# One order of VectorE's work in a fused attention and expert kernel: scan, query product, key-value product, expert chunk

## The chip, the cores and the metric

The kernel is one program for one core of a Trainium2 chip. The metric is device time in microseconds (us), the median of several executions. TensorE (PE in the profile) multiplies matrices, VectorE (DVE), ScalarE (ACT) and GpSimd (POOL) work on rows of up to 128 partitions, and SyncE (SP) only starts transfers. Each engine has its own instruction stream and goes through it in order; streams wait for one another through semaphores.

## The reference

For x of 32 sequences of 256 tokens with 128 features, the layer is x + attention(xn) + experts(xn), where xn is x normalised over its features. Cut to what matters here:

```
q, k, v = silu(xn @ Wq.T), silu(xn @ Wk.T), silu(xn @ Wv.T)    # 16 heads of 8
f = log_sigmoid(xn @ Wf.T)                                     # per head
k = k / max(norm(k per head), 1e-12)
S_t = exp(f_t) * S_(t-1) + k_t v_t^T ;  o_t = q_t S_t          # a scan over 256 tokens
o = o * sigmoid(xn @ Wg1.T @ Wg2.T)
attention = layernorm(o) * ln_w @ Wo.T
experts = sum over the 2 chosen of 8: w_e * ((xn@W0_e + b0_e) * silu(xn@W1_e + b1_e)) @ W2_e + b2_e
```

## The kernel before

**Front part.** It normalises x, makes the projections' split operands, routes every token to two of the eight experts, and builds a table that sorts the routed tokens into blocks of 512 slots, each block of one expert. The keys and their inverse norms are written to DRAM.

**Main part.** It walks over 16 units of 512 tokens (two sequences each). Beside each unit u the engines do two expert blocks, 2u and 2u+1. When the units are over, only blocks are left. A step for unit u has eight positions, v = 0 to 7. Positions 0 to 3 hold the four chunks (c = 0 to 3, 128 hidden features each) of block 2u, and 4 to 7 those of block 2u+1. Position v also belongs to value feature v of the unit.

**VectorE's work at a position**, by function: `scan` (line 1086) runs the recurrence for feature v out of the PSUM bank `kv_ps`, and writes one of two `state` buffers; `kv_product` (line 1077) multiplies the values of feature v+1 by the keys into `kv_ps`; `query_state` (line 1095) multiplies `state` of feature v-1 by the queries; `block_part` does the expert chunk of the position before: `hide` (line 1057) multiplies (h + bias) by the gated half, and at c = 3 `xs_low_part` (line 1049) comes ahead of it. Rarer work: `norm_keys` (line 1069), two memsets in `reset_decay` (line 1064), `gate_o` (line 1103), `statistics_o` and `means_o` (lines 1110 and 1118), `inverse_std_o` (line 1125).

**The waits that matter here.** Before `scan` of feature v stand waits for its `kv_product`, for `query_state` of feature v-2, which has read the same `state` buffer, and at v = 0 for the memsets:

```
wait(dve, qs_ready, at - 1)        # in scan: query_state(v-2) has finished
wait(dve, state_ready, at)         # in kv_product(v+1): scan(v) has finished
dve.wait_ge(gated_ready, n + 1)    # in hide: ScalarE's gated half
```

**The other engines.** TensorE does per position `up` (three products into `g_ps` for the gated half, three into one of two `h_ps` banks; lines 1191 to 1193). At c = 1 the second half of the preceding block comes first: `down` (lines 1339 and 1341), which waits for that block's last `hide`. Behind `up` at c = 1 stands `turn_slots` (line 1318), which turns the gathered rows of the next block; at v = 5 it is followed by `turn_outputs` (line 1370), whose result `statistics_o` reads. TensorE also projects the next unit and collects `query_state` over heads. ScalarE makes the gated half (`gate`, line 733), with Silu, scales the block's rows, and at v = 1 writes the attention rows of unit u-2 (`attn`, line 790). GpSimd's stream per step is: two gathers (line 569), the attention rows of unit u-2 added to the output (line 593), two gathers, a wait until that addition has landed, four scatters (line 585), four gathers, four scatters. Each scatter group waits until the earlier one has landed. SyncE loads expert weights, keys and values one step ahead; a value buffer v is loaded again once `kv_product` v of the unit has read it.

Of the kernel before, what the change touches and what calls it, by code (L numbers as in the profile page):

```python
# [35 lines left out]
HD = D // H  # L36
# [30 lines left out]
def build(nc, x, w_proj, wg1, wg2t, wot, ln_w, gate_b, w0, w1, w2, biases, b2,  # L67
# [11 lines left out]
    with ExitStack() as ctx:  # L79
# [253 lines left out]
        def wait(eng, semaphore, value):  # L333

            if not (isinstance(value, int) and value <= 0):
                eng.wait_ge(semaphore, value)  # L336

        def stand_apart(eng):


            eng.sem_inc(stood, 1)  # L341

        def exists(u):
            return not isinstance(u, int) or 0 <= u < UNITS
# [19 lines left out]
        def misc_at(u, item):  # L364

            if item == MISC_TURN or item == MISC_WO:
                return MISC * u + MISC + 4 + item
            if isinstance(u, int) and u == 0:
                return (0, 1, 2, None, 3)[item]
            return MISC * u - 2 + item  # L370
# [481 lines left out]
        def _(dve):  # L852
# [194 lines left out]
            def xs_low_part(b, q):  # L1047
                dve.wait_ge(xs_hi_ready, b + 1)
                dve.tensor_tensor(xs_lo[:, q], t_ps[:, :], xs_hi[:, q].bitcast(F32), sub).then_inc(xs_ready, 1)

            def hide(b, q, c):
                n = HC * b + c
                if c == 0:
                    wait(dve, down_done, b - 1)
                dve.wait_ge(gated_ready, n + 1)
                dve.wait_ge(h_done, n + 1)
                dve.scalar_tensor_tensor(out=hidden[:, q, c], in0=h_ps[c][:, :], scalar=bias_cur[:, q, c:c + 1],  # L1057
                                         in1=gated[:, c % 2], op0=add, op1=mul).then_inc(hidden_ready, 1)

            def reset_decay(u, par):  # L1060

                dve.wait_ge(decay_ready, u + 1)
                for s in range(UNIT // SEQ):
                    dve.memset(decay[:, par, SEQ * s:SEQ * s + 1], 0.0).then_inc(decay_reset, 1)  # L1064

            def norm_keys(u, par, k):

                dve.wait_ge(k_in[par], 32 * (k + 1))
                dve.tensor_tensor(k_cur[:, par], k_cur[:, par], inv_cur[:, par], mul).then_inc(kn_ready, 1)

            def kv_product(u, par, v):
                at = HD * u + v
                if v == 0:
                    dve.wait_ge(kn_ready, u + 1)
                dve.wait_ge(v_in[v], 16 * u + 16)
                wait(dve, state_ready, at)
                dve.tensor_tensor(kv_ps[:, :], v_wide[:, v], k_cur[:, par], mul).then_inc(kv_ready, 1)  # L1077

            def scan(u, par, v):

                at = HD * u + v
                if v == 0:
                    dve.wait_ge(decay_reset, 2 * u + 2)
                dve.wait_ge(kv_ready, at + 1)
                wait(dve, qs_ready, at - 1)
                dve.tensor_tensor_scan(state[:, v % 2], decay[:, par], kv_ps[:, :], 0.0, mul, add  # L1086
                                       ).then_inc(state_ready, 1)

            def query_state(u, par, v):
                at = HD * u + v  # L1090
                dve.wait_ge(state_ready, at + 1)
                if v == 0:
                    dve.wait_ge(misc_read, misc_at(u, MISC_Q) + 1)
                wait(dve, collected, at - 7)
                dve.tensor_tensor(q_state[:, v], state[:, v % 2], q_s[:, par], mul).then_inc(qs_ready, 1)  # L1095

            def gate_o(u, par):
                dve.wait_ge(collected, HD * u + HD)
                dve.wait_ge(misc_read, misc_at(u, MISC_G) + 1)
                if exists(u - 1):  # L1100
                    dve.wait_ge(misc_done, misc_at(u - 1, MISC_WO) + 1)

                dve.scalar_tensor_tensor(out=o_s[:], in0=gate_t[:, par], scalar=1.0, in1=o_ps[:, :],
                                         op0=add, op1=mul).then_inc(o_ready, 1)

            def statistics_o(u):
                dve.wait_ge(misc_done, misc_at(u, MISC_TURN) + 1)
                wait(dve, var_ready, u)
                for j in range(UT):
                    ins = dve.bn_stats(bn_o[:, j], misc_ps[:, D * j:D * j + D])  # L1110
                ins.then_inc(misc_read, 1)

            def means_o(u):
                dve.wait_ge(misc_read, misc_at(u, MISC_TURN) + 1)
                wait(dve, std_o_ready, u)
                stand_apart(dve)
                for j in range(UT):
                    ins = dve.bn_aggr(mv_o[:, j], bn_o[:, j])
                ins.then_inc(var_ready, 1)

            def inverse_std_o(u):
                dve.wait_ge(std_o_ready, u + 1)
                if exists(u - 1):
                    dve.wait_ge(misc_read, misc_at(u - 1, MISC_WO) + 1)
                dve.reciprocal(rstd_o[:], std_o[:]).then_inc(rstd_o_ready, 1)

            def block_part(b, q, c, first):

                if c == 3:
                    xs_low_part(b + 1, 1 - q)  # L1130
                if c > 0:
                    hide(b, q, c - 1)
                elif not first:
                    hide(b - 1, 1 - q, HC - 1)

            def bias_here(u, q):
                dve.wait_ge(w2_in[q], 48 * u + 48)

            def step(u, par, k, first, full, more):
                for v in range(HD):  # L1140
                    q, c = v // HC, v % HC
                    if v == 7 and more:
                        norm_keys(u + 1, 1 - par, k + par)
                    if full:
                        scan(u, par, v)
                    if c == 1:
                        bias_here(u, q)
                    block_part(2 * u + q, q, c, first and q == 0)
                    if full:
                        if v + 1 < HD:  # L1150
                            kv_product(u, par, v + 1)
                        elif more:
                            kv_product(u + 1, 1 - par, 0)
                    if v == 0 and not first:
                        query_state(u - 1, 1 - par, HD - 1)
                    if v > 0 and full:
                        query_state(u, par, v - 1)
                    if not first:
                        if v == 3:
                            gate_o(u - 1, 1 - par)  # L1160
                        if v == 6:
                            statistics_o(u - 1)
                            means_o(u - 1)
                    if v == 0 and exists(u - 2):
                        inverse_std_o(u - 2)
                    if v == 7 and more:
                        reset_decay(u + 1, 1 - par)

            dve.wait_ge(front_over, 1)
            norm_keys(0, 0, 0)  # L1170
# [1 line left out]
            xs_low_part(0, 0)  # L1172
            kv_product(0, 0, 0)
            pairs_in_steps(dve, step)
            step(UNITS, 0, UNITS // 2, False, False, False)
            inverse_std_o(UNITS - 1)
            pairs = all_pairs(dve)
# [319 lines left out]
```

## Time and profile before

| What | Value |
|---|---|
| time, median of 3 runs | 746.49 us (741.68 to 750.7) |
| the profiled execution's own time | 747.09 us |
| its span, first to last instruction | 745.4 us |
| mean granted TensorE clock | 0.922 of full speed |
| first and last scan of the main part | 172.8 and 654.0 us |

The profile is of one execution. A busy share is the part of the span in which an engine worked on an instruction that computes or issues; waits are listed by what ended them. An instruction's start may lie before the end of the one ahead of it, as the ends overlap, so what one costs on a full engine is the distance from its start to the next start.

### The profile page before, as it was taken

What the parts mean: (1) busy time and instruction counts of PE and PEld (TensorE: products, weight loads), DVE (VectorE), ACT (ScalarE), POOL (GpSimd) and SP (SyncE); (2) the same over time, 40 slices, a digit from 0 to 9 for tenths busy, and PEclk for the clock granted to TensorE, in tenths of its full rate; (3) what the DMA queues carried; (4) which work ended last, traced back from release to release, by engine and by line L of the source; (5) the groups of instructions that cost most, each with busy time, mean ns of one, the idle gap of its engine ahead of it and who ended that gap; (6) DMA issues with size and microseconds to landing.
All of it is one profiled execution on the core that took longest, in us unless ns stands there. A gap on an engine that the chain in (4) does not pass through costs nothing. (4 is left out here: it accounts for less than half of the span.)

```text
span 745.4 us, 12902 instructions
## 1 busy us (share of the span) xinstructions
PE 603.3 (81%) x3363; PEld 449.9 (60%) x3364; DVE 606.9 (81%) x1094; ACT 353.0 (47%) x794; POOL 453.9 (61%) x344
## 2 busy tenths in 40 slices
PE   1568676765899989989889998999899899887940
PEld 0356223334677777877678676777686677666830
DVE  6997888858698989889998998999999899943210
ACT  1224557762334555445644555446545464355320
POOL 0761000042377777777777877777777787686784
PEclk9987879877899999999999999999999999999985
DMA  9898365157869799797997997989979879656633
GB/s 271 292 316 291 115 202 152 43 158 220 275 164 272 191 219 248 175 270 196 221 277 158 272 233 179 275 187 235 267 181 278 212 185 290 129 112 159 142 45 31
DMA packets 102909, 151.55 MB, mean 203 GB/s; under 512 B 16738, under 2 KB 62932, under 8 KB 96980
## 3 DMA queue, kind: packets, MB, share of 16 engines
q1 hardware_dynamic: 64212, 118.45, 51.8%
q0 software_dynamic: 34048, 24.24, 22.6%
q10 hardware_dynamic: 4608, 8.39, 3.1%
q8 instruction: 16, 0.26, 0.1%
q14 instruction: 25, 0.20, 0.1%
HBM read 115.10 MB, written 40.13 MB: 208 GB/s over the span
## 5 line engine op out<-in xcount | busy, mean ns | idle before, releaser
L585 POOL DMA_INDIRECT out_rows<-y_rows,tokens_out x144 | 238.0, 1653 | 85.3 <-issue 38.7
L569 POOL DMA_INDIRECT slot_rows<-xn_dram,tokens_in x152 | 162.8, 1071 | 161.7 <-issue 140.7
L733 ACT ACTIVATE gated<-psum,bias_cur 128x512 f32<-128x512 f32 x144 | 99.1, 688 | 241.7 <-PE psum L1193 231.1
L1086 DVE TENSOR_TENSOR_SCAN state<-decay,psum 128x512 f32<-128x512 f32 x128 | 155.9, 1218 | 10.2 <-DVE decay L1064 2.5
L1341 PE MATMUL psum<-w_cur,hidden 128*128 128x128 f32 x1152 | 159.7, 294 | 0.0
L1341 PEld LDWEIGHTS psum<-w_cur,hidden 128*128 128x128 f32 x1152 | 150.7, 204 | 0.2
L1057 DVE SCALAR_TENSOR_TENSOR hidden<-psum,bias_cur,gated 128x512 f32<-128x512 f32 x144 | 106.1, 737 | 51.1 <-ACT gated L733 43.8
L1191 PE MATMUL psum<-xs_hi,w_cur 128*128 128x512 f32 x288 | 126.7, 440 | 17.3 <-issue 10.4
L1192 PE MATMUL psum<-xs_lo,w_cur 128*128 128x512 f32 x288 | 115.5, 401 | 0.0
L1193 PE MATMUL psum<-xs_hi,w_cur 128*128 128x512 f32 x288 | 115.2, 400 | 0.0
L1191 PEld LDWEIGHTS psum<-xs_hi,w_cur 128*128 128x128 f32 x288 | 55.1, 191 | 65.5 <-issue 44.4
L1077 DVE TENSOR_TENSOR psum<-v_wide,k_cur 128x512 f32<-128x512 f32 x128 | 88.2, 689 | 2.5 <-DMA v_wide<-v_dram 2.4
L1095 DVE TENSOR_TENSOR q_state<-state,q_s 128x512 f32<-128x512 f32 x128 | 87.6, 684 | 0.0
L1339 PE MATMUL psum<-b_cur,pick 128*128 128x128 f32 x144 | 46.0, 320 | 26.3 <-DVE hidden L1057 26.3
L1193 PEld LDWEIGHTS psum<-xs_hi,w_cur 128*128 128x128 f32 x288 | 55.2, 192 | 13.6
L1192 PEld LDWEIGHTS psum<-xs_lo,w_cur 128*128 128x128 f32 x288 | 55.5, 193 | 7.8
L1339 PEld LDWEIGHTS psum<-b_cur,pick 128*128 128x128 f32 x144 | 29.3, 204 | 38.2 <-DVE hidden L1057 20.8
L1191 PE MATMUL psum<-x_hi,proj_hi 128*128 128x512 f32 (+1 forms) x96 | 46.5, 484 | 4.1 <-SPq L473 1.7
L742 ACT ACTIVATE y_rows<-psum,weight_cur 128x128 f32<-128x128 f32 x144 | 40.7, 372 | 5.3 <-PE psum L1341 5.3
L1225 PE MATMUL psum<-ident,xn_all 128*128 128x128 f32 x64 | 15.9, 396 | 32.7 <-DVE xn_all L880 32.7
L1192 PE MATMUL psum<-x_lo,proj_hi 128*128 128x512 f32 (+1 forms) x96 | 42.1, 438 | 0.0
L1193 PE MATMUL psum<-x_hi,proj_lo 128*128 128x512 f32 (+1 forms) x96 | 41.8, 435 | 0.0
(150 smaller groups left out, 798.1 us busy)
## 6 DMA issues: line engine op xcount, KB each, us to landing
w_cur<-w_dram SPq DMA_DIRECT2D x37, 1024.0 KB
v_wide<-v_dram SPq DMA_DIRECT2D x128, 256.0 KB, 5.6
w_cur<-in_w SPq DMA_DIRECT2D x37, 256.0 KB
w_dram<-w_cur SPq DMA_DIRECT2D x8, 1024.0 KB, 4.9
xn_dram<-xn_all SPq DMA_DIRECT2D x16, 272.0 KB, 5.0
xn_all<-in_x SPq DMA_DIRECT2D x16, 256.0 KB, 5.2
w_raw<-in_w SPq DMA_DIRECT2D x16, 256.0 KB, 5.4
out_rows<-in_x SPq DMA_DIRECT2D x8, 512.0 KB, 8.7
```

Of the source, the lines that this page charges most:

```text
L569: pool.indirect_dma_start(slot_rows[:, q, s], None, xn_dram, bass.IndirectOffsetOnAxis(tokens_in[:, q, s:s + 1], 0)).then_inc(rows_in[q], 16)
L585: pool.indirect_dma_start(out, bass.IndirectOffsetOnAxis(tokens_out[:, q, s:s + 1], 0), y_rows[:, q, s], None, compute_op=ALU.add).then_in ...
L733: act.activation(gated[:, c % 2], g_ps[c][:, :], ACT.Silu, bias=bias_cur[:, q, HC + c:HC + c + 1]).then_inc(gated_ready, 1)
L1057: dve.scalar_tensor_tensor(out=hidden[:, q, c], in0=h_ps[c][:, :], scalar=bias_cur[:, q, c:c + 1], in1=gated[:, c % 2], op0=add, op1=mul). ...
L1077: dve.tensor_tensor(kv_ps[:, :], v_wide[:, v], k_cur[:, par], mul).then_inc(kv_ready, 1)
L1086: dve.tensor_tensor_scan(state[:, v % 2], decay[:, par], kv_ps[:, :], 0.0, mul, add).then_inc(state_ready, 1)
L1095: dve.tensor_tensor(q_state[:, v], state[:, v % 2], q_s[:, par], mul).then_inc(qs_ready, 1)
L1191: pe.matmul(out_ps, w_h, x_h, start=True, stop=False)
L1192: pe.matmul(out_ps, w_h, x_l, start=False, stop=False)
L1193: return pe.matmul(out_ps, w_l, x_h, start=False, stop=True)
L1339: pe.matmul(rows_ps, pick2[:], b2_cur[:, q], start=True, stop=False)
L1341: ins = pe.matmul(rows_ps, hidden[:, q, c, P * s:P * s + P], w2_cur[:, q, c], start=False, stop=(c == HC - 1))
```

## The change

Inside VectorE's `step`, and nowhere else, the order of calls is another. At each position it is now: `scan` of v, `query_state` of v-1, `kv_product` of v+1, then the bias wait and `block_part` with `hide`. `norm_keys` for the next unit goes from the head of position 7 to position 6, between `statistics_o` and `means_o`. `reset_decay` goes from the end of position 7 to just behind its scan. No instruction is added or removed, and all waits stay with their functions.

```diff
                 for v in range(HD):
                     q, c = v // HC, v % HC
-                    if v == 7 and more:
-                        norm_keys(u + 1, 1 - par, k + par)
                     if full:
                         scan(u, par, v)
-                    if c == 1:
-                        bias_here(u, q)
-                    block_part(2 * u + q, q, c, first and q == 0)
+                    if v == 7 and more:
+                        reset_decay(u + 1, 1 - par)
+                    if v == 0 and not first:
+                        query_state(u - 1, 1 - par, HD - 1)
+                    if v > 0 and full:
+                        query_state(u, par, v - 1)
                     if full:
                         if v + 1 < HD:
                             kv_product(u, par, v + 1)
                         elif more:
                             kv_product(u + 1, 1 - par, 0)
-                    if v == 0 and not first:
-                        query_state(u - 1, 1 - par, HD - 1)
-                    if v > 0 and full:
-                        query_state(u, par, v - 1)
+                    if c == 1:
+                        bias_here(u, q)
+                    block_part(2 * u + q, q, c, first and q == 0)
                     if not first:
                         if v == 3:
                             gate_o(u - 1, 1 - par)
                         if v == 6:
                             statistics_o(u - 1)
-                            means_o(u - 1)
+                    if v == 6 and more:
+                        norm_keys(u + 1, 1 - par, k + par)
+                    if v == 6 and not first:
+                        means_o(u - 1)
                     if v == 0 and exists(u - 2):
                         inverse_std_o(u - 2)
-                    if v == 7 and more:
-                        reset_decay(u + 1, 1 - par)
```

## Rows read from the trace of the kernel before

**Rows 1.** Page, part 1: busy us, share of the span, instructions.

```profile
PE 603.3 (81%) x3363; PEld 449.9 (60%) x3364; DVE 606.9 (81%) x1094; ACT 353.0 (47%) x794; POOL 453.9 (61%) x344
```

**Rows 2.** Busy us (count) by stretch: PE, PEld, DVE, ACT, POOL; PEclk, DMA share, GB/s.

```profile
480.00:510.00 30.00, 27.58 (x168) 21.44 (x168) 28.70 (x49) 15.89 (x38) 23.82 (x18) 1.00 0.94 231
...
656.00:745.00 89.00, 53.41 (x319) 43.14 (x317) 18.92 (x35) 28.11 (x70) 62.40 (x47) 0.83 0.50 101
```

**Rows 3.** Instruction groups on GpSimd, 399.6 to 642.7 us: busy, mean ns, idle before.

```profile
L585 POOL DMA_INDIRECT out_rows<-y_rows,tokens_out x64 | 106.7, 1668 | 34.5 <-issue 17.2 <-DMA out_rows<-attn 14.6 <-DMA out_rows<-y_rows,tokens_out 2.7
L569 POOL DMA_INDIRECT slot_rows<-xn_dram,tokens_in x65 | 71.8, 1104 | 19.8 <-issue 19.5 <-ACT attn L790 0.3
L593 POOL DMA_DIRECT2D out_rows<-attn x8 | 11.6, 1451 | 0.0
```

**Rows 4.** Timeline of GpSimd: start us, duration us, idle before in brackets.

```profile
231.12 1.62 POOL L585 DMA_INDIRECT out_rows<-y_rows,tokens_out  x1 [1.31 <-ACT tokens_out L745]
...
244.33 1.41 POOL L593 DMA_DIRECT2D out_rows<-attn  x1 [3.17 <-ACT attn L790]
...
275.15 1.41 POOL L593 DMA_DIRECT2D out_rows<-attn  x1 [1.27 <-ACT attn L790]
...
306.73 1.44 POOL L593 DMA_DIRECT2D out_rows<-attn  x1 [1.99 <-issue]
...
642.75 1.45 POOL L593 DMA_DIRECT2D out_rows<-attn  x1
```

**Rows 5.** Timeline of VectorE over one unit, from 417 to 449 us.

```profile
417.88 1.22 DVE L1086 TENSOR_TENSOR_SCAN state<-decay,psum 128x512 f32<-128x512 f32 x1 [0.25 <-DVE decay L1064]
419.01 0.72 DVE L1057 SCALAR_TENSOR_TENSOR hidden<-psum,bias_cur,gated 128x512 f32<-128x512 f32 x1
...
423.45 0.68 DVE L1095 TENSOR_TENSOR q_state<-state,q_s 128x512 f32<-128x512 f32 x1
424.24 1.22 DVE L1086 TENSOR_TENSOR_SCAN state<-decay,psum 128x512 f32<-128x512 f32 x1
425.59 0.75 DVE L1057 SCALAR_TENSOR_TENSOR hidden<-psum,bias_cur,gated 128x512 f32<-128x512 f32 x1
...
439.86 0.75 DVE L1057 SCALAR_TENSOR_TENSOR hidden<-psum,bias_cur,gated 128x512 f32<-128x512 f32 x1 [0.50 <-ACT gated L733]
...
442.80 0.38 DVE L1118 BATCH_NORM_AGGREGATE mv_o<-bn_o 128x2 f32<-128x6 f32 x4 [0.19 <-DVE bn_o L1110]
443.09 0.66 DVE L1069 TENSOR_TENSOR k_cur<-k_cur,inv_cur 128x512 f32<-128x512 f32 x1
443.67 1.21 DVE L1086 TENSOR_TENSOR_SCAN state<-decay,psum 128x512 f32<-128x512 f32 x1
...
448.72 0.72 DVE L1057 SCALAR_TENSOR_TENSOR hidden<-psum,bias_cur,gated 128x512 f32<-128x512 f32 x1
```

**Rows 6.** Timeline of TensorE: starts of the down products, and their waits.

```profile
235.27 0.33 PE L1339 MATMUL psum<-b_cur,pick 128*128 128x128 f32 x1 [1.73 <-DVE hidden L1057]
...
419.79 0.33 PE L1339 MATMUL psum<-b_cur,pick 128*128 128x128 f32 x1 [1.20 <-DVE hidden L1057]
...
434.17 0.22 PE L1339 MATMUL psum<-b_cur,pick 128*128 128x128 f32 x1
...
510.20 0.32 PE L1339 MATMUL psum<-b_cur,pick 128*128 128x128 f32 x1 [1.42 <-DVE hidden L1057]
```

**Rows 7.** The stretch at half clock after the first of these waits, by engine.

```profile
236.00:239.40 3.40, 3.40 (x18) 3.40 (x18) 3.39 (x6) 0.00 (x0) 2.79 (x3) 0.51 1.06 321
```

**Rows 8.** Timeline of VectorE behind that stretch.

```profile
242.69 0.75 DVE L1057 SCALAR_TENSOR_TENSOR hidden<-psum,bias_cur,gated 128x512 f32<-128x512 f32 x1 [1.79 <-ACT gated L733]
```

**Rows 9.** Timeline of TensorE: the longest wait for gathered rows among the units.

```profile
592.50 0.66 PE L1318 MATMUL psum<-ident,slot_rows 128*128 128x128 f32 x4 [2.86 <-DMA slot_rows<-xn_dram,tokens_in]
```

**Rows 10.** Timeline of VectorE behind that wait.

```profile
593.63 0.89 DVE L1110 BATCH_NORM_STATS2 bn_o<-psum 128x6 f32<-128x128 f32 x4 [1.94 <-PE psum L1370]
```

**Rows 11.** Page, part 5: value products over the whole run.

```profile
L1077 DVE TENSOR_TENSOR psum<-v_wide,k_cur 128x512 f32<-128x512 f32 x128 | 88.2, 689 | 2.5 <-DMA v_wide<-v_dram 2.4
```

## The prediction

> **What bounds the kernel now.** I read the shares of busy time first, as a question and not as an answer: VectorE and TensorE both stand at 81%, GpSimd at 61% [rows 1]. In the stretch of the units VectorE works 28.70 of 30 us, TensorE 27.58, while after the last unit VectorE has little left (18.92 of 89 us) and GpSimd works on for 62.40 [rows 2]. So the edit can only act while units run, from the first scan at 172.8 us to the last at 654.0, and what it wins there must still come out of an end that GpSimd sets.
>
> The second view is the groups of instructions on GpSimd, with what ended its idle time. From 399.6 to 642.7 us, 243.1 us, its busy time is 106.7 + 71.8 + 11.6 = 190.1 and its idle time 34.5 + 19.8 = 54.3, which together fill the stretch. Of the idle time 36.7 us are "issue", its own start of the next descriptor job, and 17.3 us landings of its own transfers. Only 0.3 us wait for another engine [rows 3]. From 400 us on GpSimd is full, at 243.1 / 8 = 30.4 us a unit. Over all fourteen issues of attention rows inside the units the period is (642.75 - 244.33) / 13 = 30.65 us. Ahead of 400 us GpSimd does wait for the others: 1.31 us at 231.12, 3.17 at 244.33, 1.27 at 275.15, 1.99 at 306.73, and later ones add no more than 0.3 in sum beyond the 0.30 us that every issue costs [rows 4].
>
> The third view is the timeline of VectorE and of TensorE's down products: it gives the other loop, as long as GpSimd's. In the unit from 419.01 to 448.72 us (29.71 us between the hides that release `down`) VectorE has few gaps [rows 5].
>
> **The change, part by part.**
>
> Query before hide. In the old order `scan` of v comes straight behind `query_state` of v-2, whose end it waits for: start to start 424.24 - 423.45 = 0.79 us, where the same scan behind `norm_keys`, on which it doesn't wait, follows after 443.67 - 443.09 = 0.58 [rows 5]. In the new order the key-value product and `hide` stand between, so the wait of about 0.2 us is over before the scan's turn. It was exposed ahead of four scans a unit (v = 2, 3, 5, 6). At v = 1 the reciprocal fills it now and is paid openly afterwards, which is even; at 4 and 7 other work stands between. That is 4 x 0.2 = 0.8 us of VectorE's stream. `kv_product` still waits for the end of the scan, now with the query product between them, as it had `hide` between before: no new gap.
>
> A rule of the Trainium skill speaks against this: "VectorE: DVE Perf Modes", section "The DRAIN you can't avoid", says that a semaphore after each operation costs VectorE nothing beyond the drain it pays anyway, and it would make this term zero. The 0.79 beside 0.58 us in the trace says otherwise for this pair.
>
> Are these 0.8 us on the path? The hide at 419.01 releases `down` at 419.79, TensorE comes to the next `down` at 434.17 (14.38 us later, and there waits for nobody), and the `gated` half behind it arrives for the hide at 439.86, where VectorE already sits idle 0.50 us [rows 5, 6]. So the stretch from 419.01 to 439.86, 20.85 us, is TensorE's and ScalarE's, and all four gaps lie inside it. VectorE would be early by 0.8 us more and wait for it at the gated halves. I take 0 for it, with 0.8 us a unit as the other end.
>
> Keys between statistics and means: the 0.19 us that the aggregation waits for the statistics is filled [rows 5]. Memsets behind the scan of 7: the 0.25 us before the next unit's scan goes [rows 5]. Both lie between 439.86 and 448.72 us, where VectorE is what `down` waits for (1.20 us at 419.79, 1.73 at 235.27) [rows 5, 6]. So this half shrinks from 8.86 to 8.42 us: 0.44 a unit, really on that loop.
>
> What moves and could cost. `hide` now has the query and value products ahead of it in its position; in steady state that is a shift of phase, as the sum from hide to hide is unchanged. A late value load would now also hold `hide`, and `down` behind it, but the 128 value products waited for loads 2.4 us in all [rows 11]. `norm_keys` one position earlier waits for a load started a whole step earlier, and queued behind it are the means and the scan of 7; I cost it at nothing, between 0 and the 0.66 us the operation takes. No DMA is issued by any moved call. On SyncE's queue the reloads of values and keys are freed some 0.65 us sooner; on GpSimd's nothing is passed.
>
> The clock. Behind the wait of 1.73 us at 235.27, TensorE was granted 0.51 of full speed (the lower level, 1.2 GHz) from 236.0 to 239.4 us [rows 6, 7], and the next gated half came so late that VectorE idled 1.79 us instead of 0.50 or less [rows 5, 8]. In the units TensorE waits sixteen times at this place. Of the seven waits of 1.73 us or more six had the half clock behind them; of the eight of 1.42 us or less none had [rows 6], nor had the one of 1.68 us. Less 0.44 us the waits that are now 1.73 to 2.00 become 1.3 to 1.55, between those groups and nearer the lower. I take it that most of these drops go, at about 1.4 us each, and keep "all stay" as the other end.
>
> **The sum.** TensorE's and VectorE's loop becomes 29.71 - 0.44 = 29.3 us or a little less, without the drops. GpSimd needs 30.4. So the loop stops being last early on, and the gain is what GpSimd's waits for it hold. These are, less 0.30 us each, 1.0 + 2.9 + 1.0 + 1.7, and 0.2 later: 6.8 us [rows 4]. The loop must have gained as much by then. At 244.33 it has 0.25 (first unit, without statistics) + 0.44 + 1.4 (the drop at 236) = 2.1; at 275.15 it would have 3.9, but GpSimd gives back 2.1 + 1.0 = 3.1; at 306.73, 3.1 + 1.7 = 4.8; with the rest 5.0. From there on the period is GpSimd's. The same bytes then pass in a slightly shorter time, with the DMA engines at 0.94 in that stretch [rows 2], and GpSimd waits for landings in each unit. I take off 0.5 us for that. Own time of the execution 747.09 - 4.5 = 742.6 us. That execution lies 0.6 us above the median of the three, which is nothing beside their spread of 9 us, so 742.6 us stands as the time to be measured.
>
> The stall doesn't vanish, it moves: late are next the gathered rows, at `turn_slots` of position 5, where TensorE should wait about 30.4 - 29.3 = 1.1 us in every unit. Already before it waits up to 2.86 us there [rows 9].
>
> **The rivals.**
>
> The drops of the clock stay. Then GpSimd gets only 0.7, 1.15 and 1.6 us at its three waits, and 1.9 us with the rest: 745.2 us. For it speaks that the shortened waits still reach 1.5 us.
>
> GpSimd is no bound by itself. Its jobs may take long only because VectorE and the transfers stand in phase with them. Then the unit shrinks from 30.65 to 29.3 us or, with the 0.8 us as well, 28.5: 14 x 1.35 = 19 us, 728 us. Against it: GpSimd's stretch in rows 3 is full without any wait for another engine.
>
> The gaps aren't waits but a start cost of the scan behind a product, and stay. Then 747 us. The 0.58 us behind `norm_keys` speaks against it; and the change would do little of what it says.
>
> Slower: the cushion ahead of the statistics is gone. Before, value and query product (1.2 us) lay between `hide` of position 6 and the statistics, which need TensorE's `turn_outputs`, which needs the gathered rows. At 592.50 the rows were 2.86 us late and VectorE lost only 1.94 of it [rows 9, 10]. In the new order all of the lateness stands in front of the statistics, and the 1.2 us of products come behind it, ahead of the hide that frees `down`. From late rows to that hide the way grows by 1.2 - 0.44 = 0.76 us a unit. It decides if rows are late by more than the loop's slack of 1.1 us against GpSimd in most units, as the way through `down` and the scatter then holds GpSimd too: 14 x 0.76 = 10.6 us, less the 1.9 us that stay: 755.8 us. Against it: GpSimd waited 0.3 us for other engines in eight units [rows 3], so it has slack towards them.
>
> **How the numbers follow.** Chances: forecast 0.53; drops stay 0.14; GpSimd no bound 0.14; gaps stay 0.06; slower 0.13. The forecast's own bounds run from 740.3 (all 6.8 us) to 745; if GpSimd also loses some of its 17.3 us of landing waits, to 735. The range leaves out most of the two outer rivals: 734 to 752 us. About 1%, 7.5 us, is what a measurement of this kernel can tell from no change. Faster than 739 us: the third case and a part of the first, 0.25. Slower than 754: 0.12. Within: 0.63.
>
> **What would show it.** In the changed kernel's trace: scans start 0.6 to 0.65 us behind the instruction ahead of them, with no idle before them from memsets; the aggregation has none behind the keys. VectorE's hides at positions 2 and 6 show more idle time released by ScalarE's gated half, the sign that the first half didn't shrink. GpSimd's waits at the first three attention issues shrink to the issue cost, and its period stays at 30.2 to 30.5 us. TensorE's waits for gathered rows grow to about 1 us in each unit. The half clock is rarer from 236 to 460 us. The forecast is wrong if GpSimd's period falls to 29.5 us or less without its own jobs changing, or if GpSimd waits for ScalarE late in the units.

## The result, and the profile after

The changed kernel takes 751.7 us (median of 20 runs, 746.68 to 759.23), the kernel before 742.48 us in the same series (20 runs, 736.52 to 756.19). The ratio is 1.0129, 95% interval 1.010 to 1.0158. So the change makes the kernel 1.3% slower. The forecast was 742.6 us, 4.5 us under the 747.09 us of the profiled execution. All ratios here leave out the runs that were over 1.5% slower than the fastest of their kernel, so they can differ from the ratio of the two medians by some tenths of a percent.

The profiled execution of the changed kernel took 750.14 us (span 748.4), only 3.05 us more than that of the kernel before. Most of the loss is hidden there by the front part, which the edit doesn't touch and which ended 8.3 us sooner in this execution (first scan at 164.5 us, before at 172.8). From the first scan to the last it is 490.7 us, against 481.2 before:

```profile
L1086 DVE TENSOR_TENSOR_SCAN state<-decay,psum x128: 1181/1210/1221, 164.5 to 655.2; 128x512 f32<-128x512 f32 x128
```

First part 1 of its page, and its busy time by stretch (columns as in [rows 2]):

```profile
PE 595.6 (80%) x3363; PEld 442.6 (59%) x3364; DVE 597.6 (80%) x1094; ACT 353.6 (47%) x794; POOL 462.5 (62%) x344
```

```profile
480.00:510.00 30.00, 27.09 (x168) 21.23 (x168) 27.47 (x47) 15.94 (x37) 23.27 (x18) 1.00 0.90 218
655.00:748.00 93.00, 56.52 (x332) 46.10 (x331) 21.41 (x41) 30.62 (x77) 64.97 (x49) 0.85 0.49 98
```

VectorE's busy time fell by 9 us, GpSimd's rose by 9 us, with the same instructions on each. The groups on GpSimd, changed kernel, 396.0 to 644.7 us, answer to [rows 3]:

```profile
L585 POOL DMA_INDIRECT out_rows<-y_rows,tokens_out x64 | 110.4, 1725 | 37.6 <-DMA out_rows<-attn 14.5 <-issue 13.1 <-DMA out_rows<-y_rows,tokens_out 7.9
L569 POOL DMA_INDIRECT slot_rows<-xn_dram,tokens_in x65 | 70.5, 1085 | 19.8 <-issue 19.5 <-DMA out_rows<-y_rows,tokens_out 0.3
L593 POOL DMA_DIRECT2D out_rows<-attn x8 | 11.6, 1449 | 0.0
```

The eight periods of that stretch now take 248.7 us instead of 243.1, and nothing in them waits for another engine (seven of the 0.30 us that each issue costs carry ScalarE's name). Scatters run 1725 ns instead of 1668, and the landings they wait for rose from 17.3 to 22.7 us. Over all thirteen periods, first the kernel before and then the changed one:

```profile
L585 POOL DMA_INDIRECT out_rows<-y_rows,tokens_out x104 | 173.3, 1667 | 56.1 <-issue 27.7 <-DMA out_rows<-attn 20.3 <-DMA out_rows<-y_rows,tokens_out 8.1
...
L593 POOL DMA_DIRECT2D out_rows<-attn x13 | 18.7, 1438 | 7.3 <-ACT attn L790 4.4 <-issue 2.9
```

```profile
L585 POOL DMA_INDIRECT out_rows<-y_rows,tokens_out x104 | 179.6, 1727 | 64.2 <-issue 22.4 <-DMA out_rows<-attn 22.1 <-DMA out_rows<-y_rows,tokens_out 17.7
...
L593 POOL DMA_DIRECT2D out_rows<-attn x13 | 18.8, 1447 | 0.5 <-issue 0.5
```

Of the 7.3 us of waits ahead of the attention rows 0.5 are left, as forecast. But 3.17 of the 7.3 lie ahead of the first issue, and this win doesn't show in the time: that issue comes 73.4 us behind the first scan, before it was 71.6. In the thirteen periods behind it the attention rows' waits give 3.6 us back and the gathers 2.5 (112.0 us for 104 of them, 114.5 before). Against that stand 6.3 us more of scatter time and 8.1 us more of idle time ahead of scatters, in which landings grew by 11.4 and "issue" shrank by 5.3. That is nearly the whole 8.5 us by which the thirteen periods grew. The period from one issue of attention rows to the next rose from 30.65 to (644.76 - 237.89) / 13 = 31.30 us:

```profile
237.89 1.45 POOL L593 DMA_DIRECT2D out_rows<-attn  x1
...
644.76 1.45 POOL L593 DMA_DIRECT2D out_rows<-attn  x1
```

What ended TensorE's and VectorE's waits between 200 and 655 us (total us, times, longest), changed kernel:

```profile
DVE bn_o L1110 <- PE psum L1371: 28.5, 12, 4.4
...
PE psum L1319 <- DMA slot_rows<-xn_dram,tokens_in: 25.6, 13, 3.9
...
DVE hidden L1057 <- ACT gated L733: 17.5, 30, 1.0
PE psum L1340 <- DVE hidden L1057: 14.7, 12, 1.6
```

The same view of the kernel before:

```profile
PE psum L1339 <- DVE hidden L1057: 23.1, 16, 2.0
...
PE psum L1318 <- DMA slot_rows<-xn_dram,tokens_in: 6.5, 6, 2.9
...
DVE bn_o L1110 <- PE psum L1370: 2.5, 2, 1.9
```

So in the changed kernel the gathered rows are late in almost every unit. They hold `turn_slots` and behind it `turn_outputs`, for which VectorE's statistics wait.

### The profile page after: what moved, and what is told of

The parts are those of the page before. It is cut to its first block and busy times, and to the rows that moved or that the text cites. A ratio compares the mean times of both kernels' runs of the same rounds, so it can differ in the third digit from the quotient of the medians.

```text
span 748.4 us, 12902 instructions
## 1 busy us (share of the span) xinstructions
PE 595.6 (80%) x3363; PEld 442.6 (59%) x3364; DVE 597.6 (80%) x1094; ACT 353.6 (47%) x794; POOL 462.5 (62%) x344
## 5 line engine op out<-in xcount | busy, mean ns | idle before, releaser
L585 POOL DMA_INDIRECT out_rows<-y_rows,tokens_out x144 | 248.6, 1726 | 95.5 <-DMA out_rows<-attn 34.0
L569 POOL DMA_INDIRECT slot_rows<-xn_dram,tokens_in x152 | 160.6, 1056 | 156.0 <-issue 136.6
L1342 PE MATMUL psum<-w_cur,hidden 128*128 128x128 f32 x1152 | 150.4, 284 | 0.0
L1342 PEld LDWEIGHTS psum<-w_cur,hidden 128*128 128x128 f32 x1152 | 142.2, 194 | 0.3
L1192 PE MATMUL psum<-xs_hi,w_cur 128*128 128x512 f32 x288 | 128.9, 447 | 13.4 <-issue 7.8
L1194 PE MATMUL psum<-xs_hi,w_cur 128*128 128x512 f32 x288 | 116.4, 404 | 0.0
L1192 PEld LDWEIGHTS psum<-xs_hi,w_cur 128*128 128x128 f32 x288 | 56.4, 196 | 65.8 <-issue 44.5
L1194 PEld LDWEIGHTS psum<-xs_hi,w_cur 128*128 128x128 f32 x288 | 56.0, 195 | 13.9
L1340 PE MATMUL psum<-b_cur,pick 128*128 128x128 f32 x144 | 43.3, 301 | 18.9 <-DVE hidden L1057 18.9
L1319 PE MATMUL psum<-ident,slot_rows 128*128 128x128 f32 x148 | 24.7, 292 | 32.7 <-DMA slot_rows<-xn_dram,tokens_in 32.7
L1340 PEld LDWEIGHTS psum<-b_cur,pick 128*128 128x128 f32 x144 | 27.8, 193 | 28.5 <-DVE hidden L1057 14.7
L716 ACT ACTIVATE xs_hi<-psum 128x512 fp32r<-128x512 f32 x37 | 22.4, 606 | 46.3 <-PE psum L1319 46.3
L1319 PEld LDWEIGHTS psum<-ident,slot_rows 128*128 128x128 f32 x148 | 18.2, 148 | 42.7 <-DMA slot_rows<-xn_dram,tokens_in 40.0
```

Of the source, the lines that this page charges most:

```text
L569: pool.indirect_dma_start(slot_rows[:, q, s], None, xn_dram, bass.IndirectOffsetOnAxis(tokens_in[:, q, s:s + 1], 0)).then_inc(rows_in[q], 16)
L585: pool.indirect_dma_start(out, bass.IndirectOffsetOnAxis(tokens_out[:, q, s:s + 1], 0), y_rows[:, q, s], None, compute_op=ALU.add).then_in ...
L1192: pe.matmul(out_ps, w_h, x_h, start=True, stop=False)
L1194: return pe.matmul(out_ps, w_l, x_h, start=False, stop=True)
L1340: pe.matmul(rows_ps, pick2[:], b2_cur[:, q], start=True, stop=False)
L1342: ins = pe.matmul(rows_ps, hidden[:, q, c, P * s:P * s + P], w2_cur[:, q, c], start=False, stop=(c == HC - 1))
```

## The experiments

All ratios are to the kernel before, run beside it on the same chip; a number behind a ratio is its 95% interval. The series ran on different chips, so one experiment is compared with another, or with the changed kernel, only through these ratios. Edits are shown shortened to the calls that move.

### Which part of the change costs

```diff
 scan of v                         # e1_products
+query_state of v-1
+kv_product of v+1
 block_part (hide)
-kv_product of v+1
-query_state of v-1
```

> Only the products' place is changed (scan, query product, value product, then hide); keys at the head of position 7 and memsets at its end, as before. Theory cushion (what costs is that value and query product no longer lie between the hide of position 6 and the statistics, so late gathered rows hold VectorE in full): it shows here alone, ratio 1.010 to 1.020, and VectorE's statistics wait for TensorE's turned outputs over 20 us in all. Theory traffic (once VectorE's loop is short, GpSimd alone sets the period and its own jobs and landings get longer, 16.7 us in the units of the changed kernel): this edit takes nothing from the half that was on the path, so little of it shows, ratio 0.997 to 1.005.

Measured: 754.9 us, ratio 1.0106 (1.0052 to 1.016). The new place of the products alone costs nearly all of it. The theory called traffic missed by this number; VectorE's statistics waited 30.8 us, as the cushion theory says, which the fourth experiment takes up.

```diff
-                    if v == 7 and more:            # e2_keys: to behind statistics_o
-                        norm_keys(u + 1, 1 - par, k + par)
+                    if v == 6 and more:
+                        norm_keys(u + 1, 1 - par, k + par)
```

> Only the keys' normalisation is moved, from the head of position 7 to between statistics and means. It fills 0.19 us a unit and moves nothing else: both theories 0.995 to 1.003. By traffic it is a part of the shortening and could cost 0.2 to 0.4% of the loss; by cushion it costs nothing.

Measured: ratio 1.0001 (0.9957 to 1.0045).

```diff
                         scan(u, par, v)            # e3_reset
+                    if v == 7 and more:
+                        reset_decay(u + 1, 1 - par)
```

> Only the two memsets are moved behind the scan of position 7. It takes 0.25 us a unit from the half that was on the path. Traffic: with the loop shorter the period is GpSimd's earlier and its landings grow, 1.000 to 1.006. Cushion: no loss, 0.994 to 1.000.

Measured: ratio 1.002 (0.998 to 1.0059). Neither small move costs or gives anything that can be told, though each takes its gap away.

```diff
                         scan(u, par, v)            # e4_cushion, on the changed kernel
+                    if v == 6:
+                        block_part(2 * u + q, q, c, first and q == 0)
                     ... query_state, kv_product ...
-                    block_part(2 * u + q, q, c, first and q == 0)
+                    if v != 6:
+                        block_part(2 * u + q, q, c, first and q == 0)
```

> The changed kernel with one thing taken back: at position 6 the hide stands directly behind the scan again and the two products between it and the statistics. Cushion: the loss goes, 0.993 to 1.002. Traffic: the loop is as short as in the changed kernel and the loss stays, 1.008 to 1.015.

Measured: ratio 1.0132 (1.0079 to 1.0184). The statistics waited 12.1 us in all instead of 28.5, and the loss stayed. The prediction's slower rival, the lost cushion, isn't the cause.

### What changed on GpSimd

In all traces with the attention rows and the queries as they are, nearly all lengthening of GpSimd's jobs follows one rule. Taken from the two engines' timelines between 240 and 645 us, against a usual length of 1.58 us for a scatter and 1.0 for a gather: of 1008 jobs that started while VectorE ran a query product, a value product or the keys' normalisation, 715 were longer by over 0.1 us; of 1890 that started at another time, 22. One of the longest, changed kernel: GpSimd's timeline, and then VectorE's over the same stretch.

```profile
571.97 2.64 POOL L585 DMA_INDIRECT out_rows<-y_rows,tokens_out  x1 [0.30 <-issue]
574.91 1.56 POOL L585 DMA_INDIRECT out_rows<-y_rows,tokens_out  x1 [0.30 <-ACT attn L790]
```

```profile
571.87 0.67 DVE L1095 TENSOR_TENSOR q_state<-state,q_s 128x512 f32<-128x512 f32 x1
572.46 0.70 DVE L1077 TENSOR_TENSOR psum<-v_wide,k_cur 128x512 f32<-128x512 f32 x1
573.72 0.75 DVE L1057 SCALAR_TENSOR_TENSOR hidden<-psum,bias_cur,gated 128x512 f32<-128x512 f32 x1 [0.57 <-ACT gated L733]
574.39 1.21 DVE L1086 TENSOR_TENSOR_SCAN state<-decay,psum 128x512 f32<-128x512 f32 x1
```

The job that starts under the query product takes 1.06 us more than 1.58, nearly what is left of both products (571.97 to 573.16 is 1.19). Not every job is held so long: of 26 that started with the second product following directly, ten were held into it, the others through the first alone. The next one starts under the scan and takes 1.56. The three operations named have both inputs in SBUF; scan and hide have one in PSUM. So the next kernels kept the work and moved or parted the two products.

```diff
 scan of v                         # e9_split, on the changed kernel
 query_state of v-1
+block_part (hide)
 kv_product of v+1
-block_part (hide)
```

> The changed kernel with the hide between query and value product: scan, query, hide, value. The theory now is GpSimd's jobs: in the traces so far every scatter or gather job of over 0.1 us more than its usual length started while VectorE ran a query or value product or the keys' normalisation, which are the operations with both inputs in SBUF, and the longest (2.5 to 2.6 us for 1.6) started under the query product with the value product right behind it. Split apart, a job can be held by one product only: longest scatter 2.1 us, mean 1.64 to 1.68 us against 1.73, ratio 0.993 to 1.003. Rival, the hide's place: that the hide stands later behind the scan is what costs, through down and the loads that hang on it: 1.004 to 1.012.

Measured: 741.3 us against 745.9, ratio 0.9942 (0.9905 to 0.998). One call moved turns the loss into a gain. In its profiled execution (747.86 us, well above that median) the scatters ran 1615 ns on the mean, and no job was longer than usual by over 0.6 us. The idle time ahead of them is 70.8 us, more than in either kernel above:

```profile
L585 POOL DMA_INDIRECT out_rows<-y_rows,tokens_out x104 | 167.9, 1615 | 70.8 <-DMA out_rows<-attn 28.7 <-issue 26.3 <-DMA out_rows<-y_rows,tokens_out 14.9
```

```diff
 scan of v, block_part (hide)      # e10_swap, on the kernel before
+query_state of v-1
 kv_product of v+1
-query_state of v-1
```

> The kernel before with only the two products swapped: scan, hide, query, value. Theory jobs: the pair is as long as before and no hide can wait right behind it, so scatter mean 1.64 to 1.70 us and ratio 0.997 to 1.005. Rival, that the query product ahead of the value product is itself what lengthens the jobs: mean 1.72 us or more and 1.006 to 1.015. Rival, the hide's place: 0.997 to 1.003.

Measured: 750.6 us, ratio 1.0104 (1.0038 to 1.017). The swap alone costs about 1% (the two medians differ by 0.6%). Theory jobs missed by this ratio. It lies where the first rival puts it, but the lengthening that this rival names isn't there: the scatter mean is 1645 ns. The gathers ran longer, 1135 ns against 1101 before, and all jobs together were lengthened by 20.4 us, against 19.4 before. The idle time ahead of the scatters grew instead, from 56.1 to 64.4 us.

```diff
-                pool.dma_start(one(out_units, u), attn[:, par], accum_op=ALU.add).then_inc(attn_out, 16)
+                pool.sem_inc(attn_out, 16)         # e7 on the kernel before, e8 on the changed one
```

> The kernel before without the addition of the attention rows to the output (that part of the result is left out; the semaphore is raised by GpSimd instead). GpSimd has 3 to 4 us less in each unit, 27 us instead of 30.4, and two landings less at the end. If GpSimd sets the period, the unit falls to the other loop's 29.4 us and the end is shorter: ratio 0.945 to 0.970. If it doesn't, only the end is shorter: 0.980 to 0.990.

> The changed kernel without the addition of the attention rows (same part left out). With GpSimd relieved the shorter loop can show: the unit falls to 29.0 us and this is 0.5 to 1.0% faster than the kernel before without the addition, ratio 0.940 to 0.965. If the changed order is slower in VectorE's and TensorE's own loop, it stays 1% slower than that one.

Measured: 731.1 us, ratio 0.9822 (0.9768 to 0.9875), and 709.4 us, ratio 0.9545 (0.9495 to 0.9595). With GpSimd relieved, the changed order is 3% faster than the old one. The first number is my miss: in the old order the unit doesn't fall to 29.4 us. It stays at 30.58, where it was 30.65, and TensorE falls to half clock in ten of the units, behind its waits for `hide`. So in the kernel before VectorE's and TensorE's loop, with these drops, was as long as GpSimd's. Starts of `down` and TensorE's waits for `hide`, first without the addition in the old order, then in the new one:

```profile
231.19 0.33 PE L1339 MATMUL psum<-b_cur,pick 128*128 128x128 f32 x1 [0.88 <-DVE hidden L1057]
...
537.15 0.33 PE L1339 MATMUL psum<-b_cur,pick 128*128 128x128 f32 x1 [1.90 <-DVE hidden L1057]
...
628.73 0.33 PE L1339 MATMUL psum<-b_cur,pick 128*128 128x128 f32 x1 [1.78 <-DVE hidden L1057]
```

```profile
227.32 0.33 PE L1340 MATMUL psum<-b_cur,pick 128*128 128x128 f32 x1 [1.45 <-DVE hidden L1057]
...
545.09 0.32 PE L1340 MATMUL psum<-b_cur,pick 128*128 128x128 f32 x1 [1.56 <-DVE hidden L1057]
...
602.92 0.33 PE L1340 MATMUL psum<-b_cur,pick 128*128 128x128 f32 x1 [1.51 <-DVE hidden L1057]
```

Apart from the first row the wait shrinks by about 0.4 us (1.8 to 2.0 us in the old order, mostly 1.45 to 1.57 in the new one), as forecast. The unit is (628.73 - 231.19) / 13 = 30.58 us in the old order and (602.92 - 227.32) / 13 = 28.89 in the new one. The granted clock from 200 to 620 us, again old and new:

```profile
200.00:620.00 420.00, 391.03 (x2323) 311.99 (x2325) 388.34 (x640) 215.80 (x501) 300.68 (x222) 0.96 0.84 214
```

```profile
200.00:620.00 420.00, 394.29 (x2443) 313.18 (x2442) 402.29 (x680) 227.83 (x530) 333.08 (x232) 1.00 0.86 225
```

### Both inputs in SBUF, or the touching of the two

```diff
-                dve.tensor_tensor(q_state[:, v], state[:, v % 2], q_s[:, par], mul).then_inc(qs_ready, 1)
+                dve.tensor_tensor(q_state[:, v], state[:, v % 2], kv_ps[:, :], mul).then_inc(qs_ready, 1)
                 wait(dve, state_ready, at)          # in kv_product
+                wait(dve, qs_ready, at - 1)         # e11_query_psum: both edits; e13_control: this one alone
```

> The changed kernel, but the query product takes its second factor from PSUM (the value product's bank) and not from SBUF, so it has one input in SBUF; the multiplication by the queries is left out of the result. The value product has one more wait, on the query product ahead of it. Theory jobs: GpSimd's jobs no longer get longer when they start under the query product (none over 0.1 us there), only under the value product; scatter and gather lengthening falls from 1.8 us a unit to 0.6 to 0.9, and the time is 0.8 to 1.8% under that of the control. If two inputs in SBUF have nothing to do with it, both are equal.

> Control of the run before it: the changed kernel with the queries from SBUF as they are, and only the added wait of the value product on the query product, some 0.2 us a position. Theory jobs: lengthening under the query product stays, 1.3 to 1.9 us a unit, ratio 1.005 to 1.018.

Measured: 743.4 us, ratio 0.994 (0.9904 to 0.9977), and 746.2 us, ratio 0.9955 (0.9919 to 0.9991). In e11_query_psum 43 jobs started under the query product and none was longer than usual by over 0.05 us. One pair of rows, GpSimd and then VectorE:

```profile
406.73 1.55 POOL L585 DMA_INDIRECT out_rows<-y_rows,tokens_out  x1 [0.30 <-issue]
```

```profile
406.69 0.66 DVE L1096 TENSOR_TENSOR q_state<-state,psum 128x512 f32<-128x512 f32 x1
```

In its control 38 jobs started there and were longer by 0.28 us on the mean. In all, the jobs were lengthened by 7.1 us here and by 19.9 us in the control. So it is the second input in SBUF that holds GpSimd's job. The Trainium skill has this rule ("SBUF — State Buffer", section "Who interferes with whom": a VectorE instruction with two SBUF inputs contends with a GpSimd instruction that reads SBUF), and the trace agrees.

But the forecast of 0.8 to 1.8% missed: the two ratios lie inside each other's intervals, so 12.8 us less lengthening bought no time that can be told.

The control is the surprise. I expected it to stay slow, and by the ratios it is 1.7% faster than the changed kernel by one added wait, which costs VectorE 0.2 us at every position. The wait parts the two products, here by 0.79 us from start to start instead of the 0.59 above:

```profile
480.53 0.67 DVE L1096 TENSOR_TENSOR q_state<-state,q_s 128x512 f32<-128x512 f32 x1
481.32 0.70 DVE L1078 TENSOR_TENSOR psum<-v_wide,k_cur 128x512 f32<-128x512 f32 x1
```

No job in it is longer by over 0.6 us; in the changed kernel seven are, by up to 1.14. The longest scatter falls to this:

```profile
469.16 2.14 POOL L585 DMA_INDIRECT out_rows<-y_rows,tokens_out  x1 [1.69 <-DMA out_rows<-attn]
```

The wait does a second thing. Between 200 and 655 us TensorE waits for no gathered rows any more (25.6 us in the changed kernel), but again for `hide`, as in the kernel before:

```profile
PE psum L1341 <- DVE hidden L1057: 27.7, 21, 2.0
```

So with the wait VectorE's longer stream holds TensorE in every unit, and it is no longer GpSimd alone that sets the period. It is the same in e11_query_psum (29.1 us for `hide`, 1.5 for gathered rows). In e9_split it isn't: there TensorE waits 21.9 us for gathered rows, as in the changed kernel. And the profiled execution of the control took 752.03 us, 490.4 from the first scan to the last, so this trace doesn't show the gain of the medians.

Is it the touching in general, or the swapped order? The same wait was put into the old order and into the swapped one:

```diff
                 wait(dve, collected, at - 7)        # e14_gap_before, in query_state
+                wait(dve, kv_ready, min(at + 3, 128))
```

> The kernel before with one added wait: the query product waits for the end of the value product ahead of it, some 0.2 us a position, so the two products with both inputs in SBUF no longer run one into the other. VectorE's own loop gets longer by it. Theory jobs: also in the old order no GpSimd job is lengthened by over 0.6 us, and the ratio is 0.992 to 1.002 though VectorE has 1.6 us more in each unit. If VectorE's loop is what counts in the old order, 1.005 to 1.03.

Measured: ratio 1.0022 (0.9987 to 1.0057). The query product starts 0.73 us behind the value product instead of 0.60, so VectorE has some 1.0 us more in each unit, not 1.6, and the kernel isn't measurably slower. The jobs were lengthened by 16.3 us instead of 19.4. Whether VectorE's time costs nothing, or costs what the shorter jobs give, this doesn't tell.

```diff
 e10_swap, and in kv_product:                        # e16_swap_gap
+                wait(dve, qs_ready, at - 1)
```

> The kernel before with the products swapped (which measured 1.0104), and the value product waiting for the end of the query product ahead of it. If the touching pair is the cause there too, 0.993 to 1.003 and no job lengthened by over 0.6 us. If the swapped order costs by something else, it stays at 1.006 or more.

Measured: ratio 1.0015 (0.998 to 1.005), where the swap without the wait was 1.0104; the two intervals overlap a little. Here too TensorE waits for no gathered rows, and 39.3 us for `hide`. Jobs longer by over 0.6 us: six in the kernel before, e2_keys and e10_swap, seven to nine in the changed kernel, e1_products and e4_cushion, none in any of the kernels with the wait or with the hide between the products. But there is also none in e3_reset (1.002), where the products touch as in the kernel before.

### The landings at the unit's border

```diff
-                if more:
-                    load_keys(u + 1, 1 - par)
                 for q in range(2):
                     next_block(2 * u + q, q)
+                    if more and q == 0:
+                        load_keys(u + 1, 1 - par)
```

> The changed kernel with SyncE's load of the next keys and inverse norms (two transfers of 256 KB) started behind the first block's loads and not at the head of the step, so out of the stretch where the transfer engines are full at the unit's border. If landings that are late through this burst are what the changed kernel lost, GpSimd's waits for landings fall from 2.5 to under 2 us a unit and the ratio is 0.998 to 1.006; if its jobs' length is what it lost, the ratio stays at 1.008 to 1.015.

> The version with the hide between the products (0.994 of the kernel before), with the same later load of the keys. If both terms are real and add up, 0.985 to 0.992; if the load's place is nothing, 0.990 to 0.998.

> The changed kernel with the wait between the products and the later load of the keys. The load's place gave 0.6 to 0.8% in two orders (1.0129 to 1.0049, 0.9942 to 0.9885); if the terms add, 0.986 to 0.993.

Measured: 1.0049 (1.0006 to 1.0091) for e6_keysload_after, 0.9885 (0.9834 to 0.9936; 740.1 us against 747.9) for e12_split_keysload and 1.0053 (1.0012 to 1.0094) for e17_gap_keysload. e12_split_keysload is the fastest version, 1.2% under the kernel before. But the term doesn't add: the later load gives 0.8% in the changed order, seems to give 0.6% in the split one (the intervals overlap), and costs 1% in the order with the wait, where I expected 0.986 to 0.993. It isn't explained.

These three also say more on the products. With the later load, the hide between them still gives 1.6% (e12 against e6). The wait between them gives nothing (e17 against e6), though it ends all the long jobs: e6_keysload_after has 19 of over 0.6 us, more than the changed kernel's seven, and 31.0 us of lengthening in all, and is yet the faster of the two by its ratio; e17_gap_keysload has no such job and 20.1 us.

## Why the prediction was wrong

**The number.** The forecast of 742.6 us equals the later median of the kernel before by chance: it was reckoned from an execution of 747.09 us, 4.6 above that median. As a ratio it was 0.994. The measured 751.7 us fall within the stated 734 to 752 us, but just so, by the width of the range, and the change went the other way than forecast; nothing of the reasoning is borne out by it. (The chances were reckoned for 739 and 754, not for the two ends of the range.)

**The bound.** Right for the changed kernel: GpSimd waits for no other engine in the last eight periods, its period is 31.3 us, and with less work for it the unit falls to 28.89 us (e8). For the kernel before it was half of the truth: with GpSimd relieved the unit stayed at 30.58 us (e7), as the other loop with its drops of the clock was as long.

**VectorE's gaps and the loop.** Right in kind. The gaps are gone, the first half of the unit didn't shrink (VectorE idles 0.5 to 0.7 us at the hides of positions 2 and 6), and TensorE's wait ahead of `down` is 0.4 us shorter. The loop alone is 28.89 us, where I had 29.3 or a little less. The rule of the Trainium skill that the prediction names ("VectorE: DVE Perf Modes", section "The DRAIN you can't avoid": a semaphore after each operation costs nothing extra, measured there on copies) didn't hold for these operations: in e13_control one wait moves the value product from 0.59 to 0.79 us behind the query product.

**The clock.** Half right. Without GpSimd's limit the drops do vanish (0.96 to 1.00). In the changed kernel they didn't get rarer, seven in the units instead of six. None stands behind a wait for `hide` any more, as forecast. They moved with the stall: the waits for gathered rows at `turn_slots` are now 2.0 us on the mean, where I had 1.1, and up to 3.9, and half clock stands behind the seven of 1.9 us or more. TensorE's timeline and the clock behind it, changed kernel:

```profile
590.61 0.66 PE L1319 MATMUL psum<-ident,slot_rows 128*128 128x128 f32 x4 [3.12 <-DMA slot_rows<-xn_dram,tokens_in]
```

```profile
591.20:594.50 3.30, 3.30 (x15) 1.21 (x14) 2.38 (x10) 0.60 (x1) 2.93 (x2) 0.50 1.03 329
```

**The step that failed** is the last term of the sum: "GpSimd waits for landings in each unit. I take off 0.5 us for that", with "from there on the period is GpSimd's" ahead of it, as if that period were a constant. The waits ahead of the attention rows did shrink by 6.8 us. But in thirteen periods GpSimd's scatters grew by 6.3 us and the idle time ahead of them by 8.1, where I had 0.5 for all of it, and the period rose from 30.65 to 31.30 us instead of falling to 30.4. I had read its busy time as its own work, and part of it was VectorE's: in the kernel before, 19.4 us of it are lengthening of its jobs, in the changed kernel 23.2. The reordering changed nothing in how long VectorE's products are, only what they touch, and I costed that as a shift of phase at nothing.

**The slower rival** came out near the measured ratio (755.8 us to be compared with an own time of 747.1, 1.2%) by a wrong mechanism. Its price was real at the statistics, 28.5 us of waiting, but that wasn't what held the kernel: e4_cushion took more than half of it away and the loss stayed.

**What is shown, and what is open.** The order query product and then value product, with nothing between, costs 1.0 to 1.3% with the key load in its old place, wherever the hide stands: behind the pair (the changed kernel, e1_products) or ahead of it (e10_swap). The hide between the two removes the loss, in both places of the key load (e9_split against the changed kernel, e12_split_keysload against e6_keysload_after). With a wait between them the loss is gone in two comparisons (e13_control against the changed kernel, e16_swap_gap against e10_swap) and not in the third (e17_gap_keysload against e6_keysload_after). There the wait also makes VectorE's stream the one that TensorE waits for, so these three don't show the touching alone.

It is shown too that a second input in SBUF lengthens GpSimd's jobs. That this lengthening is what costs the time isn't shown, and three comparisons speak against its sum as the price: e11_query_psum has 7.1 us of it and its control 19.9 at equal times, e10_swap has 1 us more than the kernel before and is 1% slower, and e6_keysload_after has the most of all and less loss than the changed kernel. What a later job does to a landing, and so to the idle time ahead of scatters, wasn't separated. Each trace is one execution, and the profiled ones of e9_split and e13_control were 6 to 7 us above their medians. Also open is why the touching order value then query, in the kernel before, costs less than query then value, and what the key load's place does.

## What to carry to other kernels

When an engine sets the period, ask how much of its busy time another engine puts there: list its longest jobs of a kind beside what the others ran at their starts. Here VectorE operations with both inputs in SBUF lengthen GpSimd's descriptor jobs, and an operation that reads PSUM between two of them gave 1.6 to 1.9% in this kernel; a wait between them gave 1.7% and 0.9% in two orders and nothing in two others. Whether the lengthening carries the cost has to be measured and can't be read from its sum. And a gap closed on an engine that isn't the bound is no gain in itself: its work lands elsewhere in time, perhaps under the engine that is.

## What the runs showed of the hardware

GpSimd's indirect jobs took 1.55 to 1.62 us (scatter) and 0.94 to 1.06 us (gather) when nothing held them (all traces, 240 to 645 us). Started under a VectorE product with two SBUF inputs they took up to 0.58 us more when the next operation read PSUM or came 0.2 us later, and up to 1.14 when a second such product followed directly (changed kernel; ten of 26 such jobs were held into the second). The lengthening ended with the product: it stayed 0.06 to 0.2 us under what was left of it. With the second input in PSUM it was 0.05 us or less in 43 jobs (e11_query_psum). VectorE itself didn't run longer by it: most query products took 0.66 to 0.69 us in either order.
